# More identity matmuls ahead of the first selection, started by the constants alone

### Which function is being tuned?

```python
x_vec = input                      # (512, 64, 16), rows of 64 tables
for W, b in params:                # three layers, 128 maps each
    z = jnp.einsum('bhd,bfd->bhfd', x_vec, input)
    B, h, f, d = z.shape
    z = z.reshape(B, h * f, d)
    x_vec = jnp.einsum('oc,bcd->bod', W, z) + b[None, :, None]
    outs.append(x_vec.sum(axis=2))
z = jnp.concatenate(outs, axis=1)
...
h = jnp.concatenate([z, dense_ctx], axis=1)
h = jnp.maximum(h @ W_top1 + b_top1, 0.0)
h = jnp.maximum(h @ W_top2 + b_top2, 0.0)
y = h @ W_top3
```

### Which lines change?

The count of identity matmuls becomes 50, and TensorE's wait for the first layer's weights ahead of them is dropped. The wait for the folded weights ahead of the first contraction stays.

```diff
-WARM_UP = 11
+WARM_UP = 50
...
             pe.wait_ge(consts_in, 16)
-            pe.wait_ge(w0_in, 16 * 2)
             for n in range(WARM_UP):
                 nc.tensor.matmul(t_ps[:, 0:P], ident, ident, start=True, stop=True)
             select_x0()
```

### What did one profiled run look like?

The page is one execution under the profiler, slowest core; times in us unless marked ns, Lnnn a source line. Parts: engine busy times, 40 slices in busy tenths (PEclk is TensorE's granted clock), DMA queues, the critical chain, the costliest instruction groups (busy, mean ns, idle before and its releaser), DMA issues.

```text
span 217.1 us, 2510 instructions; the slowest of 8 cores (185.8 to 217.1 us)
## 1 busy us (share of the span) xinstructions
PE 173.6 (80%) x1033; PEld 129.8 (60%) x1033; DVE 139.8 (64%) x133; ACT 53.5 (25%) x78; POOL 30.6 (14%) x36
## 2 busy tenths in 40 slices
PE   0066111139979999999699999999999999999996
PEld 0065110028858886447565655657656899988985
DVE  1061000006869969985699999999999999943100
ACT  3200000007500130003126353320132437721210
POOL 4787878500000000000000000000000000000000
PEclk9999555555999999999999999999999999999985
DMA  5978910000036994002888963600076400000000
GB/s 97 310 243 288 286 13 8 6 0 0 3 50 150 231 230 117 0 0 29 157 181 279 335 204 101 191 0 0 3 143 146 153 0 3 0 3 0 3 3 0
DMA packets 8466, 21.53 MB, mean 99 GB/s; under 512 B 1398, under 2 KB 4855, under 8 KB 7048
## 3 DMA queue, kind: packets, MB, share of 16 engines
q1 hardware_dynamic: 7432, 21.12, 36.1%
q0 software_dynamic: 1024, 0.26, 1.4%
HBM read 17.05 MB, written 0.39 MB: 80 GB/s over the span
## 4 chain that ended last, share of the span: by engine, by line
PE 55%; issue 21%; DVE 15%; DMA 7%; ACT 1%; SPq 1%; DVEq 0%
PE l_ps L613 30%; DVE low L449 7%; DVE prod L410 7%; DMA w<-in_w_second 5%; PE l_ps L671 4%; PE l_ps L620 3%; PE g_ps L715 3%; PE l_ps L621 3%; PE l_ps L628 3%; PE l_ps L715 2%; DMA x1h<-x 2%; PE g_ps L699 2%; PE t_ps L727 2%; PE l_ps L687 2%; PE g_ps L660 1%
## 5 line engine op out<-in xcount | busy, mean ns | idle before, releaser
L613 PE MATMUL l_ps<-prod,w 128*128 128x256 f32 (+1 forms) x342 | 102.9, 449 | 3.1 <-DVE prod L410 3.0
L613 PEld LDWEIGHTS l_ps<-prod,w 128*128 128x128 f32 x342 | 63.5, 191 | 29.3 <-issue 20.4
L410 DVE TENSOR_TENSOR prod<-x1h,x0f 128x2048 f32<-128x2048 f32 x30 | 68.4, 2284 | 4.7 <-DMA x1h<-x 3.7
L500 ACT ACTIVATE high<-prod 128x1024 fp32r<-128x1024 f32 (+2 forms) x28 | 28.1, 1003 | 81.0 <-DVE prod L410 48.8
L410 DVE TENSOR_TENSOR prod<-x0h,x0f 128x512 f32<-128x512 f32 (+2 forms) x30 | 19.7, 720 | 36.3 <-ACT x0f L556 34.0
L449 DVE TENSOR_TENSOR low<-prod,high 128x1024 fp32r<-128x1024 f32 (+2 forms) x28 | 32.2, 1151 | 3.2 <-ACT high L500 3.1
L280 POOL DMA_INDIRECT emb<-in_table,table_rows x32 | 30.4, 951 | 10.9 <-issue 8.4
L620 PE MATMUL l_ps<-high,w_high 128*128 128x256 f32 (+1 forms) x75 | 31.1, 434 | 0.0
L715 PE MATMUL g_ps<-emb,x1h 128*128 128x128 f32 x24 | 5.5, 311 | 22.3 <-issue 22.3
L621 PE MATMUL l_ps<-high,w_low 128*128 128x256 f32 (+1 forms) x75 | 23.0, 327 | 0.0
L620 PEld LDWEIGHTS l_ps<-high,w_high 128*128 128x128 f32 x75 | 14.1, 188 | 5.7 <-ACT high L500 3.7
(11 more groups left out here) (53 smaller groups left out, 79.9 us busy)
## 6 DMA issues: line engine op xcount, KB each, us to landing
w<-in_w SPq DMA_DIRECT2D x4, 1024.0 KB, 11.3
w<-in_w_whole SPq DMA_DIRECT2D x2, 1088.0 KB
x0f<-x0f_dram SPq DMA_DIRECT2D x2, 1024.0 KB, 12.9
x1h<-x SPq DMA_DIRECT2D x8, 256.0 KB, 5.6
w<-in_w_parts SPq DMA_DIRECT2D x1, 1920.0 KB
x1h<-x SPq DMA_DIRECT2D x14, 128.0 KB, 3.2
w<-in_w_first SPq DMA_DIRECT2D x1, 1152.0 KB
w<-in_w_second SPq DMA_DIRECT2D x1, 1024.0 KB
```

Source lines behind the costliest of these rows:

```text
L410: return nc.vector.tensor_tensor(to(rows, first, count), left.unsqueeze(1).to_broadcast([right.shape[0], count, cols]), right, ALU.mult)
L500: nc.scalar.activation(high[:, g.split % 2, 0:n * g.cols], prod[:, g.buf, tile_cols(g, len(g.whole), n)], ACT.Copy).then_inc(high_ready, 1)
L613: mm = nc.tensor.matmul(sums_to(g), whole_weights(g, t), prod[:, g.buf, tile_cols(g, n, 1)], start=g.first and n == 0, stop=g.last and not ...
```

### What were the times without the change?

| | before |
|---|---|
| median of 3 runs | 218.87 us (218.62 to 219.2) |
| profiled execution | 219.02 us |
| span of the slowest core (core 5) | 217.1 us |
| span of the fastest core (core 1) | 185.8 us |
| TensorE busy, core 5 | 173.6 us (80%) |
| VectorE busy, core 5 | 139.8 us (64%) |
| identity matmuls (L727), busy | 4.1 us, 22 records |
| idle of TensorE ahead of L715 matmuls into g_ps, released by "issue" | 22.3 us |

### What was predicted before the run?

The prediction took TensorE on one die, whose creeping selection delays the first contraction, as the bound. Removing the span difference and adding the longer warm-up gave 219.0 - 27.4 + 1.2 = 192.8 us, say 193 us, range 191 to 221 us.

### Did it help?

New time over old: 1.0251, so slower.

| | before | after |
|---|---|---|
| median | 218.75 us (218.6 to 219.2, 4 runs) | 224.22 us (223.04 to 225.81, 4 runs) |
| profiled execution | 219.02 us | 223.04 us |
| slowest core, span | core 5, 217.1 us | core 1, 220.4 us |
| first contraction on that core | 52.55 us | 58.19 us |

The change makes the kernel slower by 5.5 us; the ratio is 1.0251, 95% interval 1.0186 to 1.0317. In some executions further cores ran at a mean granted clock near 0.80 and the kernel took 239 to 242 us; such executions of the kernel before and of the experiments are left out of the comparisons, except with the late start, where all six were of this kind.

The account below looks back on a forecast made before the run.

Parts of the forecast that it names:

- The creep answers to an abrupt start.: TensorE's early selection: an abrupt start was inferred to trigger the creep; an earlier, longer warm-up would remove it, saving 27.4 us.
- The slow die falls to the other one's time.: Whole kernel: without the creep the slow die loses the 27.4 us span difference, 217.1 against 189.7 us, giving about 193 us.
- The warm-up ends near 18.2 us.: TensorE ahead of the selection: 100 records from 4.91 us end near 18.2 us against 16.96 us; selection loses about 1 us.
- The rival: the creep strikes the warm-up, 220.5 us.: TensorE's warm-up: creep comes anyway, half its records left, first contraction 1 to 2 us later, kernel 220.5 us; slower 0.32.

Follow-up runs that it names:

- the late start: Against the kernel before: no identity matmuls, and TensorE begins its selection only when all 32 gathers have landed; 239.67 us.
- the last two experiments: Against the kernel before: 64 identity matmuls with the weights wait dropped, 226.5 us; no identity matmuls and selection only after all 32 gathers, 239.67 us.

### Why was the prediction wrong?

The forecast was 193 us, with a range of 191 to 221 us; the kernel took 224.22 us against 218.75 us before.

**The main cause.** On the cores that set the time TensorE creeps early in the kernel, about one matmul record in 1.5 to 3 us (a matmul of the warm-up or the selection leaves two records), until about 46.6 us after the first instruction. What it has not done by then it works off behind the creep, ahead of the first contraction. With 50 identity matmuls 61 records were left (13 of the warm-up and all 48 of the selection) where 16 had been, and the first contraction moved from 52.55 to 58.19 us. The runs show that the count does it: 50 matmuls with the old start took 225.99 us, 11 with the new start 218.37 us, the time of before; 64 with the new start took 226.5 us, none with the old start 216.92 us. In these kernels TensorE started at anything from 4 to 17 us; on the slowest core of the five with work left, the creep ended at 46.4 to 46.9 us, and with no work left the late releases still held the first contraction to 48.18 us and 51.04 us. What the creep is stays open; that the records left behind it cost the time does not depend on it.

**"The creep answers to an abrupt start."** This step carried the forecast, and it is wrong. TensorE had been busy for 11 us without a break when the creep set in at 15.2 us. With a start at 4.4 us and a pause from 9.5 to 17.6 us the creep came; with no warm-up at all, it came; with the most abrupt start tried, no warm-up and TensorE's first matmul at 44.5 us, it came on no core of the profiled execution (though by then the time in which the others creep was nearly over). On the slowest cores it set in 6 to 11 us into an unbroken stretch of work, but with that late start TensorE was busy for 15 of the first 16 us and nothing crept. What sets it off is not settled. It may belong to a time after the program's start, or to something that runs in that time, such as the gathers, whose last one GpSimd issues at about 42 us; no run separated these.

**"The slow die falls to the other one's time."** This took the good die's 190 us as a floor that the change would not touch. After the change the die without a creep ran at a granted clock of 0.81 from about 31 us on and ended at 209.8 us, though its first contraction started at 23.96 us, 0.8 us later than on the good die before. The change need not be what took the clock: in five of seven executions of the kernel before, beside the last two experiments, two or four cores of the die that sets no time also had a mean clock of 0.84 to 0.88 and ended at 204 to 211 us. A kernel freed of the creep could have met that clock too; by this row it would have ended near 210 us, not 193, but no run was free of the creep with an early start.

**"The warm-up ends near 18.2 us."** Right where nothing creeps: on core 5 after the change it ran from 4.42 to 18.76 us, with the selection behind it at 18.60 us.

**The rival: the creep strikes the warm-up, 220.5 us.** The right mechanism, at the wrong size. It had half of the warm-up worked off ahead of the selection at a cost of 1 to 2 us. That did not follow from its own rows: half of 100 records at 0.118 us are 5.9 us, and some 4.5 us if the creep lets a dozen through. The term that was mis-sized is the work behind the creep: before the change 32 of the 48 selection records went through ahead of or during the creep, and now none did. That is 45 records more behind it and 5.64 us, not 1 to 2 us. In the profiled execution 2.3 us of this came back later, most of it because the slowest core kept the full clock to its end (16 records in 2.00 us instead of 3.67 us), so the profiled spans differ by 3.3 us; the medians differ by 5.5 us.

**The dropped wait.** It neither harms nor helps with 11 matmuls (218.37 against 218.53 us). With 50 it gives back 1.8 us (225.99 to 224.22 us), as the earlier start has 29 more records done by the creep's end (61 left instead of 90).

### What carries over to other kernels?

When an engine is held for a stretch that has a fixed end, count what is queued in front of the first useful instruction at that end; every dummy in the queue costs its full time there, even if it looked hidden on the undisturbed cores. Read a warm-up's worth on the slowest core, and take it away once as a test: here no warm-up was the fastest of the seven, 216.92 us against 218.53 us with 11 matmuls beside it. Before taking the fast cores' time as the goal, see whether something else takes the place of the hindrance, as the 0.81 clock did on the die without a creep.

### What did the runs show of the hardware?

- In the creep not only the issue of matmuls is late but also the release of what waits for them: with no warm-up the last selection record lies at 26.70 us, and ScalarE's next bank was released only at 46.38 us. Before the change it was so too: the eight records of the first bank end at 17.86 us, and ScalarE copied it at 49.77 us. Whether the matmuls themselves ended late is not shown.
- The creep precedes the slow clock. On core 1 after the change TensorE did 4 records from 15 to 18 us at a granted clock of 1.00, and the clock was 0.50 from 20 us on. The Trainium skill, page "TensorE: Matmul & The Clock Gate", section "What's actually happening", says that the clock is gated down to 1.2 GHz when the engine has been idle; the trace agrees, with 0.50 after the gaps began.
- A granted clock of 0.81, neither of the two levels (0.50 and 1.00, which are 1.2 and 2.4 GHz), came in these traces on cores that had not crept: from about 31 us on the second die after the change, and on core 2 with the late start, which had 0.88 from 65 to 70 us and 0.81 behind that; there the 64 contraction records from 62 us on took 16.00 us instead of the 14.05 us of core 4. The Trainium skill, the same page, section "Seeing it yourself", tells of a current limiter that takes a whole die to 13/16 of the clock when three of its cores run dense matmuls. The level agrees (13/16 is 0.8125); "a whole die" does not: with the late start core 2 had fallen by 75 us, while core 0 of the same die was at 1.00 until 100 us and fell later. And before the change four cores of a die ran at a mean clock of 0.986 or more to the end, at 185.8 to 190.1 us.
- In each trace with a creep it is on the cores of one die: cores 4 to 7 before, cores 0 to 3 after, and cores 4 to 7 again with 64 matmuls. What chooses the die is not shown.
